# Two-level Strassen kernel: another order of products and programs, and one inner token sum loaded from device memory in the layers of 4096 inputs without a gate

**Profile.** How to read it: one execution, slowest core, us unless ns; L and a number is a source line. 1 busy time by engine, 2 the same in 40 slices (tenths; PEclk the granted TensorE clock), 3 DMA queues, 4 the chain that set the end, 5 groups by cost and what they waited for, 6 DMA issues and landing times.

```text
span 1749.8 us, 36657 instructions; the slowest of 8 cores (1739.1 to 1749.8 us)
## 1 busy us (share of the span) xinstructions
PE 1679.9 (96%) x10792; PEld 1056.5 (60%) x10896; DVE 1322.7 (76%) x1955; ACT 484.3 (28%) x1006; POOL 125.3 (7%) x166
## 2 busy tenths in 40 slices
PE   5999999999999999999999899999999999999997
PEld 3466666666666556666666456666666466646664
DVE  6766666666666688898988687778876888678873
ACT  4233344444454411111111022222222111112111
POOL 0000000000000000000000000000000011111111
PEclk9999999999999999999999999999999999999999
DMA  8455555545446645655556734555549578998874
GB/s 289 134 158 169 170 157 147 152 151 167 145 145 228 208 152 173 202 183 182 170 191 222 243 127 156 169 162 164 169 157 293 170 172 195 239 253 180 175 162 56
DMA packets 80111, 312.33 MB, mean 178 GB/s; under 512 B 9264, under 2 KB 9264, under 8 KB 76720
## 3 DMA queue, kind: packets, MB, share of 16 engines
q1 hardware_dynamic: 54000, 200.83, 38.2%
q0 software_dynamic: 23072, 67.12, 14.8%
q10 hardware_dynamic: 2848, 42.04, 7.4%
HBM read 242.84 MB, written 75.50 MB: 182 GB/s over the span
## 4 chain that ended last, share of the span: by engine, by line
PE 85%; DVE 5%; DMA 4%; issue 4%; DVEq 0%; SPq 0%; ACT 0%; ACTq 0%; POOL 0%; POOLq 0%
PE ps L805 50%; PE ps L845 34%; DMA sW<-X 2%; DMA sM<-ZS 1%; DMA sW<-TS 1%; PE ps L778 1%; DVE sW L1096 1%; DVE sW L1069 1%; DVE sW L1074 1%; DVE sW L1132 1%; DVE sW L1058 1%; DVE sM L1173 1%; DMA GS<-sM 0%; DVE sF L1132 0%; DVE ps L1150 0%
## 5 line engine op out<-in xcount | busy, mean ns | idle before, releaser
L805 PE MATMUL ps<-sF,sW 128*128 128x512 bf16 (+1 forms) x4264 | 974.4, 380 | 17.6 <-DVE ps L1150 3.9
L805 PEld LDWEIGHTS ps<-sF,sW 128*128 128x128 f16 x4368 | 423.4, 98 | 483.4 <-issue 29.7
L845 PE MATMUL ps<-sF,sW 128*128 128x256 bf16 (+1 forms) x4376 | 537.3, 273 | 13.4 <-DVE sW L1096 12.9
L845 PEld LDWEIGHTS ps<-sF,sW 128*128 128x128 f16 x4376 | 426.6, 98 | 113.1 <-issue 16.2
L1096 DVE TENSOR_TENSOR sW<-sW 128x1024 f16<-128x1024 f16 (+1 forms) x580 | 312.1, 565 | 36.0 <-PE ps L845 27.1
L845 PE MATMUL ps<-sW 128*128 128x256 bf16 x1896 | 239.2, 274 | 8.3 <-DMA sW<-TS 4.2
L845 PEld LDWEIGHTS ps<-sW 128*128 128x128 f16 x1896 | 183.8, 98 | 49.0 <-issue 15.4
L1173 DVE TENSOR_TENSOR sM<-ps,sM 128x512 f32<-128x512 f32 (+1 forms) x200 | 136.9, 685 | 36.5 <-ACT sM L1509 26.4
L1464 ACT ACTIVATE ps<-ps 128x256 f32<-128x256 f32 x145 | 53.3, 368 | 366.9 <-PE ps L845 366.9
L1137 DVE TENSOR_TENSOR ps<-ps,sP 128x256 f32<-128x256 f32 x145 | 62.3, 430 | 103.9 <-PE ps L845 101.6
L1064 DVE TENSOR_TENSOR sW<-sW 128x2048 f16<-128x2048 f16 (+1 forms) x94 | 89.7, 958 | 31.8 <-PE ps L845 19.9
(11 more groups left out here) (47 smaller groups left out, 639.8 us busy)
## 6 DMA issues: line engine op xcount, KB each, us to landing
sW<-W SPq DMA_DIRECT2D x128, 512.0 KB, 4.1
sW<-WC SPq DMA_DIRECT2D x64, 512.0 KB, 4.2
sW<-TS SPq DMA_DIRECT2D x63, 512.0 KB, 4.4
sW<-WX SPq DMA_DIRECT2D x32, 512.0 KB, 4.9
sW<-WZ SPq DMA_DIRECT2D x32, 512.0 KB, 4.3
sW<-WO SPq DMA_DIRECT2D x32, 512.0 KB, 6.1
OUT<-sM POOLq DMA_DIRECT2D x64, 256.0 KB, 6.1
ZS<-sM POOLq DMA_DIRECT2D x16, 512.0 KB, 4.5
```

The source lines that it names most:

```text
L805: mm = e.matmul(ps[home(m, g)][:], w[:, k * 128:(k + 1) * 128], x[:, k * TH:(k + 1) * TH], start=(begin and k == 0), stop=(k == nk - 1), s ...
L845: mm = e.matmul(ps[bank][:, lo:lo + 256], w[:, k * 128:(k + 1) * 128], x[:, k, :], start=(start and k == 0), stop=(k == n - 1), skip_group ...
```

**Timings so far.**

- median of 3 runs: 1758.27 us (1753.71 to 1919.85)
- the profiled execution: 1751.38 us, its span 1749.8 us
- spans of the cores: 1739.1 to 1749.8 us
- granted clock of TensorE, by core: 0.996 to 0.999 of full speed
- TensorE busy: 1679.9 us, 96%
- VectorE busy: 1322.7 us, 76%
- ScalarE busy: 484.3 us, 28%
- GpSimd busy: 125.3 us, 7%
- moved by DMA: 312.33 MB, mean 178 GB/s

**Reference program.**

```python
xn = _layernorm(x, axis=-1)                                  # 8192 x 2048
# branch 1
xz = jnp.einsum('bsh,ih->bsi', xn, W_in)                     # to 2 * 4096
a, z = jnp.split(xz, 2, axis=-1)
a = jnp.einsum('bsk,ik->bsi', a, conv_w)                     # 4096 to 4096
b1 = jnp.einsum('bsi,hi->bsh', a * D * silu(z), W_out)       # 4096 to 2048
# branch 2
h = relu(jnp.einsum('bpd,hd->bph', xn, W1) + b1_)            # 2048 to 4096
h = relu(jnp.einsum('bpd,hd->bph', h, W2) + b2_)             # 4096 to 4096
b2 = jnp.einsum('bpd,od->bpo', h, W3) + b3_                  # 4096 to 2048
return x + b1 + b2
```

**Modification.** Three things are changed. First, `ON_CHIP` leaves sum 3 out for layers 4, 5 and 6, so that it is stored once and loaded at later uses, as sum 2 is. Second, the order of TensorE's products (product 3 of the second pair goes into the next `q`, product 7 later, stages of products 1 and 2 apart), and with it the orders of VectorE's and ScalarE's programs and the place of one `load_block`. Third, some waits stand later within a stage: `inner_b` starts after the first of ScalarE's two copies, and `inner_c` waits for its weights before it waits for VectorE's addition. `weights_there` stands in each product's function. Function `token_sum` returns at once for a sum that is loaded. The core of the diff:

```diff
-ON_CHIP = {3: (3, 4), 4: (3, 4), 5: (3, 4), 6: (3, 4)}
+ON_CHIP = {3: (3, 4), 4: (4,), 5: (4,), 6: (4,)}
...
             def refill(q, m, i):
 
+                if q <= Q1:
+                    return
...
                         store_sum(q, 1, 3)
                 if n4 and since(q) == 2:
                     store_sum(p, 4, 2)
-                if N <= QL:
-                    load_block(n0, 3)
                 if n4:
                     refill(p, 4, 2)
                     if steady:
@@ -671,6 +672,8 @@
                     if new:
                         store_sum(q, 2, 2)
                         store_sum(q, 1, 4)
+                if N <= QL:
+                    load_block(n0, 3)
...
             def product_6(g):
+                weights_there(6, g)
                 e.wait_ge(s_u1, done(g))
                 product(g, 6)
 
             def product_3(g):
+                weights_there(3, g)
                 e.wait_ge(s_v, done(g))
                 product(g, 3)
...
             def product_7(g):
                 e.wait_ge(s_v, done(g))
+                weights_there(7, g)
                 product(g, 7)
 
             def product_4(g):
+                weights_there(4, g)
                 e.wait_ge(s_u3, done(g))
                 product(g, 4)
...
             def inner_b(q, m):
-                e.wait_ge(s_i11[m], 2 * nth(m, q))
+                e.wait_ge(s_i11[m], 2 * nth(m, q) - 1)
                 inner(q, m, 2, home(m, 2 * q), 0)
                 weights(q, m, 2)
                 tokens(q, m, 2)
+                e.wait_ge(s_i11[m], 2 * nth(m, q))
                 inner(q, m, 6, scratch(m, q), 0).then_inc(s_ib[m], 1)
 
             def inner_c(q, m):
-                e.wait_ge(s_i12[m], nth(m, q))
                 weights(q, m, 3)
                 tokens(q, m, 3)
+                e.wait_ge(s_i12[m], nth(m, q))
                 inner(q, m, 7, scratch(m, q), 0).then_inc(s_ih[m], 1)
                 weights(q, m, 4)
                 inner(q, m, 3, home(m, 2 * q), 256).then_inc(s_ic[m], 1)
 
             def inner_d(q, m):
+                tokens(q, m, 4)
                 e.wait_ge(s_i21[m], nth(m, q))
-                tokens(q, m, 4)
                 inner(q, m, 4, home(m, 2 * q + 1), 0).then_inc(s_id[m], 1)
...
-            product_3(3)
...
                 if q in QFIRST:
+                    product_3(p1)
                     product_7(p0)
...
                 elif nested(4, p):
                     inner_a(q, 5)
-                    product_7(p0)
+                    product_3(p1)
                     inner_b(q, 5)
                     inner_a(p, 4)
                     inner_c(q, 5)
-                    product_7(p1)
+                    product_7(p0)
                     inner_b(p, 4)
                     inner_d(q, 5)
                     inner_a(q, 1)
                     inner_c(p, 4)
+                    product_7(p1)
                     inner_b(q, 1)
                     inner_d(p, 4)
                     inner_a(q, 2)
...
                     inner_d(q, 2)
                 else:
                     inner_a(q, 5)
+                    product_3(p1)
+                    inner_b(q, 5)
                     product_7(p0)
-                    inner_b(q, 5)
-                    product_7(p1)
                     inner_c(q, 5)
                     inner_a(q, 1)
-                    product_4(p0)
+                    product_7(p1)
                     inner_d(q, 5)
                     inner_b(q, 1)
+                    product_4(p0)
+                    inner_c(q, 1)
                     inner_a(q, 2)
                     product_4(p1)
-                    inner_c(q, 1)
+                    inner_d(q, 1)
                     inner_b(q, 2)
                     product_6(g0)
-                    inner_d(q, 1)
                     inner_c(q, 2)
                     product_6(g1)
                     inner_d(q, 2)
                 product_3(g0)
-                product_3(g1)
+            product_3(L)
...
+                if q <= Q1:
+                    inner_sum(q, 5, 2)
+                    inner_sum(q, 1, 1)
+                    inner_sum(q, 5, 3)
+                    inner_sum(q, 5, 4)
+                    inner_sum(q, 1, 2)
+                    inner_sum(q, 1, 3)
+                    inner_sum(q, 1, 4)
+                    inner_sum(q, 2, 1)
+                    inner_12(q, 5)
+                    if q < Q1:
+                        sum_1(n0)
+                    inner_sum(q, 2, 2)
+                    close_22(p0)
+                    inner_22(q, 5)
+                    if q < Q1:
+                        sum_1(n1)
+                    sum_2(g0)
+                    inner_sum(q, 2, 3)
...
+                if nested(4, p):
+                    close_12(p0)
+                    inner_sum(q, 5, 2)
+                    inner_sum(q, 5, 3)
+                    if since(q) == 2:
+                        token_sum(p, 4, 1)
+                        token_sum(p, 4, 2)
+                    inner_sum(q, 5, 4)
+                    inner_sum(p, 4, 1)
+                    token_sum(q, 5, 3)
+                    inner_12(q, 5)
+                    inner_sum(p, 4, 2)
+                    token_sum(q, 5, 4)
+                    close_12(p1)
+                    token_sum(p, 4, 3)
+                    inner_sum(p, 4, 3)
+                    inner_22(q, 5)
+                    inner_sum(p, 4, 4)
+                    inner_sum(q, 1, 1)
+                    inner_12(p, 4)
+                    sum_2(g0)
+                    close_22(p0)
+                    inner_sum(q, 1, 2)
+                    inner_22(p, 4)
+                    inner_sum(q, 1, 3)
+                    token_sum(q, 1, 3)
+                    inner_sum(q, 1, 4)
+                    token_sum(p, 4, 4)
+                    sum_2(g1)
+                    inner_sum(q, 2, 1)
+                    close_22(p1)
+                    inner_12(q, 1)
+                    token_sum(q, 1, 4)
+                    close_21(p0)
+                    inner_sum(q, 2, 2)
+                    inner_22(q, 1)
+                    inner_sum(q, 2, 3)
+                    token_sum(q, 2, 3)
+                    inner_sum(q, 2, 4)
+                    inner_12(q, 2)
+                    close_21(p1)
+                    token_sum(q, 2, 4)
+                    if N <= QL and N not in QFIRST:
+                        sum_1(n0)
+                    sum_4(g0)
+                    if N <= QL and N not in QFIRST:
+                        sum_1(n1)
+                    inner_22(q, 2)
+                    make_v(g0)
+                    close_11(g0)
+                    sum_3(g0)
+                    make_v(g1)
+                    if N <= QL and N not in QFIRST:
+                        inner_sum(N, 5, 1)
+                    sum_4(g1)
+                    sum_3(g1)
+                    close_11(g1)
+                    continue
...
-                    token_sum(q, 5, 4)
-                    inner_12(q, 5)
-                    sum_2(g0)
-                    close_22(p0)
-                    inner_sum(p, 4, 2)
-                    inner_22(q, 5)
-                    inner_sum(p, 4, 3)
-                    inner_sum(p, 4, 4)
-                    token_sum(p, 4, 3)
-                    inner_sum(q, 1, 1)
-                    close_22(p1)
-                    inner_sum(q, 1, 2)
-                    inner_12(p, 4)
-                    sum_2(g1)
-                    token_sum(p, 4, 4)
-                    inner_22(p, 4)
-                    close_21(p0)
-                    inner_sum(q, 1, 3)
-                    inner_sum(q, 1, 4)
-                    inner_12(q, 1)
-                    inner_sum(q, 2, 1)
...
                 elif n4:
                     inner_11(q, 5)
                     out(p1, "12")
+                    inner_11(p, 4)
+                    inner_21(q, 5)
                     copy_u3(p0)
-                    out(p0, "22")
-                    inner_11(p, 4)
-                    copy_p5(g0)
-                    copy_u3(p1)
-                    inner_21(q, 5)
-                    out(p1, "22")
+                    inner_11(q, 1)
                     if before:
                         load_next(s, "11")
+                    out(p0, "22")
+                    copy_p5(g0)
+                    inner_21(p, 4)
+                    copy_u3(p1)
+                    out(p1, "22")
+                    inner_11(q, 2)
                     copy_p5(g1)
-                    inner_11(q, 1)
-                    inner_21(p, 4)
-                    inner_11(q, 2)
+                    inner_21(q, 1)
                     out(p0, "21")
+                    copy_u1(g0)
                     out(p1, "21")
-                    copy_u1(g0)
-                    inner_21(q, 1)
                     copy_u1(g1)
                     if before:
                         load_next(s, "12")
-                    if before:
                         e.wait_ge(s_m[6], plain(6, g1))
                         load_next(s, "22")
```

(118 more changed lines are left out.)

2 lines of the change are left out of this document (removed).

**Estimate beforehand.** The prediction took TensorE to set the time, with only its idle time able to shrink. Order -10, added copies +3 and idle elsewhere -1 gave -8 us on 1758.27: 1750 us, range 1737 to 1769.

**Outcome.** The edit cost 3.1% of the run time.

The changed kernel took 1809.42 us (median, 1808.28 to 1813.05) against 1756.7 us for the kernel before: a ratio of 1.031, 95% interval 1.0284 to 1.0335, so 3.1% or some 54 us slower. The profiled execution has a span of 1806.7 us, and every core is slower (1790.2 to 1806.7 us), at a granted clock of 0.982 to 0.986 where it was 0.996 to 0.999.

A forecast was written before the change was run, and what follows sets the result against it.

The forecast's parts named there:

- The 48 us taken off VectorE: Layers 4 to 6: 39 inner token sums at 1.22 us leave VectorE, nearly all off the path.
- 39 loads and 12 stores, 27 MB, cost 3 us: Layers 4 to 6: the sums return as 512 KB copies where DMA is at 0.91; 3 us lost.
- the existing 63 loads: Copies of token sums in the kernel before: 4.4 us each, holding TensorE for 4.2 us.
- the way to the slower side: Layers 4 to 6: added DMA delays new loads, 27 us, no order gain, 1785 us; slower by over 2%: 0.04.
- the 0.91: DMA share before the change, given where the added loads and stores come back.
- The new order removes 10 of the 15.85 us idle between 700 and 1000 us: In 700:1000, moving product 7, inner sums and copies apart removes about two thirds of TensorE's idle time, 10 us.
- The 1 to 3%: TensorE's idle share outside 700:1000, which may win or lose a microsecond or two.
- The sum: Whole kernel: -10 + 3 - 1 = -8 us on 1758.27, giving 1750 us.

**Why the prediction was wrong.**

The forecast was 1750 us; the kernel took 1809.42 us, some 54 us more than the kernel before. The main cause is the 39 added loads of token sums from device memory: put alone into the kernel before, they cost 28 us (1781.0 against 1752.8 us). Some 22 of these lie in the 15 loads of layers 5 and 6, since with loads in layer 4 alone the cost was 6.5 us. The 15 land late because the DMA engines are nearly full there (a share of 0.94 between 1450 and 1600 us): with seven eighths of the output's additions taken away, the loads cost layers 5 and 6 together 6 us instead of 20 to 25. TensorE stands for the copies for 17.8 to 31.5 us, by core, instead of 2.5 to 7.2, and runs at 0.94 of its clock in that stretch instead of 0.99. The second cause is the new order: alone it costs 18 us (1770.7 us). The last 8 us show only with both together, and where they lie is open.

- *The 48 us taken off VectorE are nearly all off the path.* Right. With the loads alone VectorE had that work taken off, and its inner weight sums held TensorE behind 1000 us for 2.8 us, as before. Work that comes off an engine which isn't the bottleneck bought nothing.
- *39 loads and 12 stores, 27 MB, cost 3 us.* This is the step that failed most. The volume was right (26.8 MB), the cost nine times too small: the loads alone cost 28 us. The estimate took the existing 63 loads, which held TensorE for 4.2 us, and scaled that. But those ran at a DMA share of 0.5 to 0.7 for the most part, and between 1450 and 1600 us the share was 0.91 already. There the time of a copy isn't fixed: on cores 0 and 6 the loads of token sums in that stretch took 5.0 and 6.6 us in the median before, 7.2 and 7.3 us with the loads added, and 5.3 and 6.1 us with the loads added and the output's additions cut to an eighth. The forecast named the way to the slower side, delays of 27 us from late loads, 1785 us, and gave it a chance of 4%; the 0.91 was the reason to give it more. Its total is what the loads alone cost, but the shares differ: it put 15 us on layers 5 and 6 and 12 us on layer 4, where the runs show some 22 and 6. It also counted no loss from the order, and so came out 24 us short even then.
- *The new order removes 10 of the 15.85 us idle between 700 and 1000 us, and elsewhere, where TensorE is idle for 1 to 3%, it may win or lose a microsecond or two.* Wrong in place and in sign. TensorE's idle time in that stretch rose to 23.67 us. One wait at the start of layer 4 grew from 4.27 to 12.45 us; the rest was 11.6 us before and 11.2 after, so next to nothing of it was removed. The 1 to 3% didn't fit the rows either: between 1450 and 1600 us 6.54 of 150 us were idle, 4.4%. The gain came where the page had no wait to speak of: with the new order in layers 0 to 2 alone the kernel took 1742.0 us, 10 us less than before. In layers 3 to 6 the order loses some 29 us, most of it from layer 4 on: with the order alone, layers 4 to 6 take 40 and 26 us more than before on cores 0 and 6 (774.7 and 784.1 us before, 814.3 and 810.3 after). What shows there is the wait at the start of layer 4, where VectorE's gate stands for the load of Z while 8 MB of inputs are being loaded: 12.6 to 17.7 us over the eight cores with the order alone, at most 8.8 before, and TensorE's longest wait for an inner weight sum is 8.6 to 14.7 us there instead of 1.4 to 4.3. Behind 1250 us there are 8.2 us of waits for inner weight sums instead of 2.8, one of 6.8 us for a copy that took 27.3 us, and a clock of 0.97 to 0.98 instead of 0.98 to 1.00. Which of the order's moves does it is open; only the whole order was taken back.
- *The sum had no term for the clock.* Idle time was counted once. Behind a wait of 4 us and one of 12 us alike, TensorE ran its next 5 us at 0.5 of its clock; over the whole span the mean went from 0.996 to 0.984, and the inner products alone took 12.7 us more.

**What to carry to other kernels.**

Before work is traded for DMA, look at the DMA share of the very stretch in which the loads will run, and at what else is issued there: 24 loads at a share of 0.6 to 0.7 cost some 6 us, 0.3 us each, and 15 where it was 0.84 to 0.94 for the most part cost 1.3 to 1.7 us each. A kernel whose TensorE is 96% busy has little to win from another order and much to lose, so a new order wants to be judged stage by stage; here it won 10 us in layers 0 to 2 and lost 29 us behind them, and the total hid both. A late load in a trace isn't yet the cost of the change: the longest one here, 27.6 us, was as long (27.3 us) with no load added, and only the run with the order alone told. Count each stall of TensorE with the slow stretch behind it.

**What the runs showed of the hardware.**

- A load of 512 KB from device memory to the chip took 4.4 us in the median at a mean DMA rate of 178 GB/s over the span, 5.0 us with 39 loads added (191 GB/s), and 5.9 us in the new order, at 188 GB/s with the added loads and at 176 GB/s without them. So the mean rate doesn't tell how long a load takes. The longest, 27.6 us, ran beside three loads of 2 MB from another queue and six of 512 KB from its own; in the kernel before one took 24.2 us in such a place.
- The additions of output tiles to device memory weigh on the kernel though TensorE never waits for them: cut to an eighth of their columns they bring 6.5 us, 0.4% (1745.8 against 1752.3 us; ratio 0.9928, 0.9884 to 0.9972), mostly in layer 5, 184.4 against 187.4 and 189.2 us, and the DMA share between 1450 and 1600 us falls from 0.91 to 0.63.
- A stall of 4.27 us was followed by as low a clock (0.51 of full over the next 5 us) as one of 12.45 us (0.50).
